# Four graph layers on one core: TensorE's loop over chunks in the attention layer written out, its numerators one tile behind the denominators, and slots of tau given back by their own readers

## The chip, the cores and the metric

The kernel runs on one core of a Trainium2 chip. The metric is the device time of one execution in microseconds (us), lower being better. TensorE is called PE in the profile (PEld is its weight load), VectorE is DVE, ScalarE is ACT, GpSimd is POOL, and SyncE, which issues most DMAs, is SP. All data is float32, and a float32 matrix product appears in the trace as two passes, each a weight load and a MATMUL.

## The reference

Four graph layers run one after the other over x (4096 nodes, 128 features) and a 4096 x 4096 adjacency matrix, each with a residual and a layer norm. The layer that the change touches is the third, an attention with four heads of 32 features:

```python
h_prime = (x @ weight.T).reshape(n, heads, f_out)
alpha_src = jnp.sum(h_prime * att_src, axis=-1)
alpha_dst = jnp.sum(h_prime * att_dst, axis=-1)
C = alpha_src[None, :, :] + alpha_dst[:, None, :]
adj_t = adj_matrix.T[..., None]
tau = adj_t * jnp.exp(jnp.maximum(0.2 * C, C))
tau_sum = jnp.sum(tau, axis=1, keepdims=True)
att_weights = tau / tau_sum
z = jnp.einsum('mnh,nhf->mhf', adj_t * att_weights, h_prime)
return z.reshape(n, heads * f_out) + bias
```

So the denominator of a node and head is the sum over neighbours of tau, and the numerator the sum of tau times the adjacency times h_prime.

## The kernel before

The layers are numbered 0 to 3; the attention is layer 2. The output nodes are cut into 8 chunks of 512 (NCH, CH). In layer 2 a chunk goes through 32 tiles of 128 neighbours (NT), numbered nt. A tile's adjacency, 128 x 512, lies in a ring of four blocks of four tiles each, which SyncE loads with one DMA of 1 MB a block. Each engine has a program of its own, in a fixed order written out by hand, and they meet at semaphores. On every engine the first chunk of layer 2 stands by itself and a hardware loop (Fori) runs over later ones: on TensorE (line 645) over chunks 1 to 6, with chunk 7 written behind it, on ScalarE over chunks 1 to 6 as well, and on VectorE, POOL and SyncE over chunks 1 to 7.

For each tile:

- VectorE (l2_chunk, from line 1285) makes tau for the four heads, one operation a head in the order 3, 2, 1, 0, from a bank of PSUM (which holds the exponentials of the chunk's nodes), a column of weights and the adjacency. tau has four slots (NTAU). Head 3, and head 2 in odd tiles, are made as a mask ("masked"), with their weights moved into TensorE's operands.
- POOL (square, line 349) multiplies heads 0 to 2 (0 and 1 in odd tiles) of tau by the adjacency, in one instruction at L356, into a slot of tau2.
- ScalarE squares masked heads of tau into tau2 (l2_square_masked, line 897) and the adjacency of the next tile into a_sq (l2_square_a, line 890).
- TensorE (l2_den, l2_low_sums and l2_num, lines 568 to 620) adds up three groups of four products: the denominators of the four heads into bank 5, "lower sums" that correct for the masked heads into bank 7 and bank 5, and the numerators into bank 4. The four products of a group lie in four column groups of the array and run side by side. The numerators' last product signals l2_mult.

One l2_mult per tile tells four engines that a tile is done with: VectorE waits for that of four tiles before it overwrites a slot of tau, POOL and ScalarE before they overwrite a slot of tau2 and a_sq, and SyncE before it loads a ring block again. VectorE's wait is

```python
if not (first and nt < NTAU):
    dve.wait_ge(l2_mult, c * NT + (nt - NTAU + 1))
```

The tail of a chunk (division, layer norm, projection for layer 3) is worked off during the next one, at tile numbers fixed in the text of each engine: l2_tail_low, l2_tail_numerators, l2_transpose and l2_project on TensorE (tiles 2, 6, 16 and 18), l2_invert, l2_combine, l2_aggregate, l2_scale and l2_keep_h on VectorE (tiles 6, 11, 12, 15 and 20), and on ScalarE l2_take (line 860, tile 0), which copies the denominators (bank 5), the lower sums (bank 7) and the numerators (bank 4) out of PSUM, and the rest at tiles 13 to 17. The small statistics of the norm lie in a corner of bank 6. TensorE also prepares the next chunk at tiles 21, 23, 25 and 27 (l2_spread, one product each), from which ScalarE makes the exponentials (L759) and, in l2_live, copies them into banks 0 to 3 as VectorE's last tile of the chunk frees them.

Of the kernel before, what the change touches and what calls it, by code (L numbers as in the profile page):

```python
# [15 lines left out]
NT = N // P  # L16
CH = 512
NCH = N // CH
# [7 lines left out]
NTAU = 4  # L26
# [18 lines left out]
def half_masked(nt):  # L45

    return nt % 2 == 1


def masked_squares(nt):  # L50

    return sum(1 + half_masked(i) for i in range(nt + 1))


# [23 lines left out]
def gnn_layers_kernel(nc, adjT, adj, x_nat, x_T, wpack, cpack, rpack, out):  # L78
# [5 lines left out]
    with ctx:  # L84
# [3 lines left out]
        def sem(name):  # L88
            return ctx.enter_context(nc.semaphore(name))
# [82 lines left out]
        def sum_bank(c):  # L172
# [34 lines left out]
                "xT_staged", "x_kept", "h_product", "h_kept"))  # L207
        l2_den_taken, l2_low_taken, l2_consts, l2_a_sq, l2_c_sq, l2_den_tr, l2_rden = (
            sem("l2_" + n) for n in ("denominators_taken", "low_taken", "constants", "a_squared", "c_squared",
                                     "denominators_transposed", "denominators_inverted"))  # L210
# [171 lines left out]
        def _(pe):  # L382
# [185 lines left out]
            def l2_den(c, nt, tail):  # L568

                flags = dict(start=(nt == 0), stop=(nt == NT - 1))  # L570
                slot = nt % NTAU
                if tail and nt == 0:
                    pe.wait_ge(l2_den_taken, c)
                pe.wait_ge(l2_tau, (c * NT + (nt + 1)) * HEADS)
                for h in range(HALF):
                    mm(bank[5][h * FO:h * FO + 1, :], en[:, nt, h:h + 1], tau[:, slot, h, :], **flags)  # L576
                mm(bank[5][HALF * FO:HALF * FO + 2, :], wd_h[:, nt, :], tau[:, slot, HALF, :], **flags)  # L577
                mm(bank[5][MASKED * FO:MASKED * FO + 3, :], wd_m[:, nt, :], tau[:, slot, MASKED, :],  # L578
                   start=(nt == 0), stop=False)

# [41 lines left out]
            def l2_chunk(c, tail, prepare):  # L622
                for nt in range(NT):
                    l2_den(c, nt, tail)
                    l2_low_sums(c, nt, tail)
                    l2_num(c, nt, tail)
                    if tail and nt == 2:
# [16 lines left out]
            l2_chunk(0, tail=False, prepare=True)  # L644
            with pe.Fori(1, NCH - 1) as c:
                l2_chunk(c, tail=True, prepare=True)
            l2_chunk(NCH - 1, tail=True, prepare=False)
            l2_tail_low(NCH - 1)
            l2_tail_numerators(NCH - 1)
# [29 lines left out]
        def _(act):  # L679
# [180 lines left out]
            def l2_take(c):  # L860
                act.wait_ge(l2_low, c + 1)
                fn(agg2[:, :], bank[5], ACT.Copy).then_inc(l2_den_taken, 1)
                fn(low[:, :], bank[7], ACT.Copy).then_inc(l2_low_taken, 1)
                act.wait_ge(l2_mult, (c + 1) * NT)
                fn(agg[:, :], bank[4], ACT.Copy).then_inc(l2_acc_taken, 1)
# [39 lines left out]
            def l2_chunk(c, tail, prepare, first=False):  # L905
                l2_square_a(c, 0, first)
                for nt in range(NT):
# [5 lines left out]
                    if nt < NT - 1:  # L913
                        l2_square_a(c, nt + 1, first)
                    if tail and nt == 13:
                        l2_rstd_seed(c - 1)
# [51 lines left out]


            l2_take(NCH - 1)  # L970
            seed(0, 0, fresh=True)
            seed(0, 2, fresh=True)
# [15 lines left out]
        def _(dve):  # L988
# [296 lines left out]
            def l2_chunk(c, tail, first=False):  # L1285
                for nt in range(NT):
                    if nt % TPB == 0:
                        block_loaded(dve, 2, c, nt // TPB)
                    if not (first and nt < NTAU):
                        dve.wait_ge(l2_mult, c * NT + (nt - NTAU + 1))  # L1290
                    a = ring[:, nt // TPB % RING, nt % TPB, :]
                    for i, h in enumerate(HEAD_ORDER):
                        if nt == 0:
                            dve.wait_ge(l2_v, c * HEADS + (i + 1))
                        if tail and nt == 12 and i == HEADS - 1:
                            o.settle()

                        v.scalar_tensor_tensor(out=tau[:, nt % NTAU, h, :], in0=bank[h], scalar=wn[:, nt, h:h + 1],  # L1298
# [153 lines left out]
```

## Time and profile before

| | |
|---|---|
| median of 3 runs | 1675.54 us |
| lowest and highest | 1672.66 and 1678.0 us |
| the profiled execution | 1675.7 us |
| its span, first to last instruction | 1673.9 us |
| TensorE's mean granted clock, share of full speed | 0.972 |
| TensorE, VectorE, ScalarE, POOL busy | 1540.0, 1487.4, 1016.8, 871.9 us |

The profile shows one execution. Busy times are per engine; an engine's idle time is listed with what ended it, as the semaphores tell ("released by"). A stretch that waited for nothing the trace shows is called "issue". The 1.8 us between the span and the execution's own time lie around the first and last instruction.

### The profile page before, as it was taken

To read this page: it belongs to the slowest core of one execution; us is meant where nothing else is said; L and a number is where in the kernel's file an instruction comes from. 1 tells how busy PE (TensorE), PEld (TensorE's weight loads), DVE (VectorE), ACT (ScalarE), POOL (GpSimd) and SP (SyncE) were. 2 spreads that over 40 slices of the span, in tenths; PEclk is the share of its full clock that TensorE was granted. 3 is DMA by queue.
4 is the path that set the end of the run, shared out by engine and by line. 5 is a ranking of instruction groups with operands and counts; after the bars stand their busy time and mean duration, and the time that the engine had idled before them with its cause. 6 is when DMAs were issued, how large, how long until landed. Compare 5 with 4: busy or idle time off the path is not lost. (4 is left out here: it accounts for less than half of the span.)

```text
span 1673.9 us, 24852 instructions
## 1 busy us (share of the span) xinstructions
PE 1540.0 (92%) x8502; PEld 584.7 (35%) x8502; DVE 1487.4 (89%) x2080; ACT 1016.8 (61%) x1224; POOL 871.9 (52%) x303
## 2 busy tenths in 40 slices
PE   7999998999999779998998989989899995988887
PEld 3444444444444322322322222232222222433333
DVE  5788888899999789898997979989899998999996
ACT  1000006999999755655555555546556548999995
POOL 0010011111111279999898989989899992111210
PEclk9999999999999879999999999999999997999999
DMA  9778788888888512222221222222122224777661
GB/s 385 249 284 280 275 284 306 312 336 330 323 314 320 209 73 77 102 79 100 76 88 65 101 77 88 89 77 101 68 86 101 86 92 194 277 263 270 263 269 45
DMA packets 43864, 310.32 MB, mean 185 GB/s; under 512 B 4993, under 2 KB 4994, under 8 KB 6658
## 3 DMA queue, kind: packets, MB, share of 16 engines
q1 hardware_dynamic: 39026, 273.91, 44.6%
q10 hardware_dynamic: 4752, 35.13, 5.2%
q8 instruction: 70, 1.15, 0.3%
q14 instruction: 16, 0.13, 0.0%
HBM read 273.37 MB, written 35.65 MB: 185 GB/s over the span
## 5 line engine op out<-in xcount | busy, mean ns | idle before, releaser
L356 POOL TENSOR_TENSOR work<-work,ring 128x1536 f32<-128x1536 f32 (+1 forms) x256 | 745.0, 2946 | 52.2 <-DVE work L1298 52.0
L1298 DVE SCALAR_TENSOR_TENSOR work<-ps,wn,ring 128x512 f32<-128x512 f32 x1024 | 680.4, 742 | 57.5 <-PE ps L619 57.2
L619 PE MATMUL ps<-work,gat 128*32 128x512 f32 x1280 | 274.7, 606 | 13.9 <-POOL work L356 13.9
L589 PE MATMUL ps<-work,gat 128*32 128x512 f32 x512 | 266.6, 603 | 20.1 <-issue 13.3
L576 PE MATMUL ps<-work,en 128*1 128x512 f32 x1024 | 270.1, 600 | 13.3 <-DVE work L1298 13.3
L619 PE MATMUL ps<-work,wp 128*32 128x512 f32 x512 | 267.2, 604 | 0.0
L601 PE MATMUL ps<-ring,wd_a 128*3 128x512 f32 x512 | 266.4, 602 | 0.0
L578 PE MATMUL ps<-work,wd_m 128*3 128x512 f32 x512 | 265.2, 600 | 0.0
L577 PE MATMUL ps<-work,wd_h 128*2 128x512 f32 x512 | 265.2, 600 | 0.0
L666 PE MATMUL ps<-work,xt 128*128 128x512 f32 x512 | 228.6, 601 | 27.2 <-ACT work L953 25.4
L900 ACT ACTIVATE work<-work 128x512 f32<-128x512 f32 x256 | 161.1, 629 | 140.2 <-DVE work L1298 138.9
L405 PE MATMUL ps<-ring,xa 128*128 128x512 f32 x512 | 230.1, 606 | 7.8 <-DMA ring<-in_adjT_dram 7.3
L405 PE MATMUL ps<-ring,xb 128*128 128x512 f32 x512 | 229.2, 599 | 8.4 <-ACT agg L792 8.4
L342 POOL TENSOR_TENSOR xa<-stage,bc 128x512 f32 x8 | 38.3, 4783 | 256.2 <-DVE stage L1065 256.2
L338 POOL COPY xb<-stage 128x512 f32 x8 | 22.3, 2783 | 247.9 <-DVE stage L1065 247.9
L666 PEld LDWEIGHTS ps<-work,xt 128*128 128x128 f32 x512 | 95.7, 191 | 155.4 <-issue 125.4
L405 PEld LDWEIGHTS ps<-ring,xa 128*128 128x128 f32 x512 | 97.5, 194 | 123.6 <-issue 113.8
L1110 DVE TENSOR_TENSOR work<-work,ring 128x2048 f32<-128x2048 f32 x56 | 130.2, 2325 | 10.9 <-DMA ring<-in_adjT_dram 9.6
L405 PEld LDWEIGHTS ps<-ring,xb 128*128 128x128 f32 x512 | 96.3, 192 | 122.8 <-issue 122.6
L370 POOL TENSOR_TENSOR t<-xt,sdg 128x512 f32 (+1 forms) x8 | 21.6, 2698 | 219.8 <-DVE ve L1046 195.4
L593 PE MATMUL ps<-work,attd 128*32 128x512 f32 x256 | 131.0, 593 | 0.0
L619 PE MATMUL ps<-work,t 128*32 128x512 f32 x256 | 130.7, 592 | 0.0
(207 smaller groups left out, 2857.4 us busy)
## 6 DMA issues: line engine op xcount, KB each, us to landing
ring<-in_adjT_dram SPq DMA_DIRECT2D x160, 1024.0 KB, 4.9
ring<-in_adj_dram SPq DMA_DIRECT2D x64, 1024.0 KB, 4.8
s_kept<-work ACTq DMA_DIRECT2D x32, 1024.0 KB, 5.6
work<-s_kept SPq DMA_DIRECT2D x32, 1024.0 KB, 4.8
out_dram<-stage SPq DMA_DIRECT2D x8, 256.0 KB, 5.4
xt<-in_x_T_dram ACTq DMA_DIRECT2D x1, 1536.0 KB, 8.1
xa<-in_x_nat_dram SPq DMA_DIRECT2D x1, 1024.0 KB, 13.5
wp<-in_wpack_dram SPq DMA_DIRECT2D x1, 704.0 KB, 16.1
```

Of the source, the lines that this page charges most:

```text
L356: nc.gpsimd.tensor_tensor(tau2[:, nt % NTAU, 0:k, :], tau[:, nt % NTAU, 0:k, :], a.unsqueeze(1).broadcast_to([P, k, CH]), ALU.mult).then_i ...
L405: last = mm(bank[0], x[:, jt * P:(jt + 1) * P], ring[:, b % RING, t, :], start=(jt == 0), stop=(jt == NT - 1))
L576: mm(bank[5][h * FO:h * FO + 1, :], en[:, nt, h:h + 1], tau[:, slot, h, :], **flags)
L577: mm(bank[5][HALF * FO:HALF * FO + 2, :], wd_h[:, nt, :], tau[:, slot, HALF, :], **flags)
L578: mm(bank[5][MASKED * FO:MASKED * FO + 3, :], wd_m[:, nt, :], tau[:, slot, MASKED, :], start=(nt == 0), stop=False)
L589: mm(bank[7][0:FO, :], g_m, tau2[:, slot, MASKED, :], **flags)
L593: mm(bank[7][2 * FO:3 * FO, :], neg_h[:, nt // 2 * FO:(nt // 2 + 1) * FO], tau2[:, slot, HALF, :], start=False, stop=(nt == NT - 1))
L601: last = mm(bank[5][MASKED * FO:MASKED * FO + 3, :], wd_a[:, nt, :], a, start=False, stop=(nt == NT - 1))
L619: last = mm(bank[4][h * FO:(h + 1) * FO, :], g, tau2[:, slot, h, :], **flags)
L666: last = mm(sum_bank(c), xt[:, jt * P:(jt + 1) * P], inv[:, b, t * CH:(t + 1) * CH], start=(jt == 0), stop=(jt == NT - 1))
L900: fn(tau2[:, slot, MASKED, :], tau[:, slot, MASKED, :], ACT.Square).then_inc(l2_c_sq, 1)
L1298: v.scalar_tensor_tensor(out=tau[:, nt % NTAU, h, :], in0=bank[h], scalar=wn[:, nt, h:h + 1], in1=a, op1=ALU.mult, op0=ALU.is_lt if h == M ...
```

## The change

TensorE's loop over chunks 1 to 6 becomes a Python loop, so that its instructions are written out chunk after chunk. The numerators of a tile are multiplied after the denominators and lower sums of the next one; those of a chunk's last tile come in tile 0 of the next chunk, and after the last chunk by themselves. The last denominator product of each tile signals a new semaphore, l2_den_read. VectorE waits, ahead of a tile, for the denominators and for ScalarE's squares of the tile that had the slot (four tiles before), and ahead of the tile's second operation for POOL's square of that tile; it no longer waits for the numerators. ScalarE's copy of the numerators leaves l2_take and stands one step later in tile 0, behind the square of tile 1's adjacency.

```diff
--- before.py
+++ after.py
@@ -50,6 +50,11 @@
 def masked_squares(nt):
 
     return sum(1 + half_masked(i) for i in range(nt + 1))
+
+
+def squares_before(nt):
+
+    return masked_squares(nt - 1) if nt > 0 else -sum(1 + half_masked(i) for i in range(nt, 0))
 
 
 class Order:
@@ -205,8 +210,8 @@
                 "d_spread", "v_next", "v_live", "tau", "squared_pool", "low_complete", "tile_multiplied",
                 "acc_taken", "tail_transposed", "variance", "rstd_seed", "rstd", "normed", "transposed",
                 "xT_staged", "x_kept", "h_product", "h_kept"))
-        l2_den_taken, l2_low_taken, l2_consts, l2_a_sq, l2_c_sq, l2_den_tr, l2_rden = (
-            sem("l2_" + n) for n in ("denominators_taken", "low_taken", "constants", "a_squared", "c_squared",
+        l2_den_read, l2_den_taken, l2_low_taken, l2_consts, l2_a_sq, l2_c_sq, l2_den_tr, l2_rden = (
+            sem("l2_" + n) for n in ("denominators_read", "denominators_taken", "low_taken", "constants", "a_squared", "c_squared",
                                      "denominators_transposed", "denominators_inverted"))
         s_sel = sem("selections")
 
@@ -576,7 +581,7 @@
                     mm(bank[5][h * FO:h * FO + 1, :], en[:, nt, h:h + 1], tau[:, slot, h, :], **flags)
                 mm(bank[5][HALF * FO:HALF * FO + 2, :], wd_h[:, nt, :], tau[:, slot, HALF, :], **flags)
                 mm(bank[5][MASKED * FO:MASKED * FO + 3, :], wd_m[:, nt, :], tau[:, slot, MASKED, :],
-                   start=(nt == 0), stop=False)
+                   start=(nt == 0), stop=False).then_inc(l2_den_read, 1)
 
             def l2_low_sums(c, nt, tail):
 
@@ -623,7 +628,10 @@
                 for nt in range(NT):
                     l2_den(c, nt, tail)
                     l2_low_sums(c, nt, tail)
-                    l2_num(c, nt, tail)
+                    if nt > 0:
+                        l2_num(c, nt - 1, tail)
+                    elif tail:
+                        l2_num(c - 1, NT - 1, tail)
                     if tail and nt == 2:
                         l2_tail_low(c - 1)
                     if tail and nt == 6:
@@ -642,9 +650,10 @@
             pe.wait_ge(l2_consts, 1)
             pe.wait_ge(s_sel, 1)
             l2_chunk(0, tail=False, prepare=True)
-            with pe.Fori(1, NCH - 1) as c:
+            for c in range(1, NCH - 1):
                 l2_chunk(c, tail=True, prepare=True)
             l2_chunk(NCH - 1, tail=True, prepare=False)
+            l2_num(NCH - 1, NT - 1, True)
             l2_tail_low(NCH - 1)
             l2_tail_numerators(NCH - 1)
             l2_transpose(NCH - 1)
@@ -861,6 +870,8 @@
                 act.wait_ge(l2_low, c + 1)
                 fn(agg2[:, :], bank[5], ACT.Copy).then_inc(l2_den_taken, 1)
                 fn(low[:, :], bank[7], ACT.Copy).then_inc(l2_low_taken, 1)
+
+            def l2_take_numerators(c):
                 act.wait_ge(l2_mult, (c + 1) * NT)
                 fn(agg[:, :], bank[4], ACT.Copy).then_inc(l2_acc_taken, 1)
 
@@ -912,6 +923,8 @@
                         l2_take(c - 1)
                     if nt < NT - 1:
                         l2_square_a(c, nt + 1, first)
+                    if tail and nt == 0:
+                        l2_take_numerators(c - 1)
                     if tail and nt == 13:
                         l2_rstd_seed(c - 1)
                     if tail and nt == 15:
@@ -968,6 +981,7 @@
 
 
             l2_take(NCH - 1)
+            l2_take_numerators(NCH - 1)
             seed(0, 0, fresh=True)
             seed(0, 2, fresh=True)
             sense(0, 0)
@@ -1286,14 +1300,18 @@
                 for nt in range(NT):
                     if nt % TPB == 0:
                         block_loaded(dve, 2, c, nt // TPB)
-                    if not (first and nt < NTAU):
-                        dve.wait_ge(l2_mult, c * NT + (nt - NTAU + 1))
+                    free = not (first and nt < NTAU)
+                    if free:
+                        dve.wait_ge(l2_den_read, c * NT + (nt - NTAU + 1))
+                        dve.wait_ge(l2_c_sq, c * masked_squares(NT - 1) + squares_before(nt - NTAU + 1))
                     a = ring[:, nt // TPB % RING, nt % TPB, :]
                     for i, h in enumerate(HEAD_ORDER):
                         if nt == 0:
                             dve.wait_ge(l2_v, c * HEADS + (i + 1))
                         if tail and nt == 12 and i == HEADS - 1:
                             o.settle()
+                        if free and i == 1:
+                            dve.wait_ge(l2_sq_g, c * NT + (nt - NTAU + 1))
 
                         v.scalar_tensor_tensor(out=tau[:, nt % NTAU, h, :], in0=bank[h], scalar=wn[:, nt, h:h + 1],
                                                in1=a, op1=ALU.mult,
```

## Rows read from the trace of the kernel before

**Rows 1.** Order of time (start us, us, engine, line): both ends of layer 2.

```profile
597.67 49.82 POOL L356 TENSOR_TENSOR work<-work,ring 128x1536 f32<-128x1536 f32 x17 [11.02 <-DVE work L1298]
...
1352.73 31.04 POOL L356 TENSOR_TENSOR work<-work,ring 128x1536 f32<-128x1536 f32 x10 [0.23 <-DVE work L1298]
...
1383.82 0.62 PE L619 MATMUL ps<-work,gat 128*32 128x512 f32 x2 [1.58 <-POOL work L356]
```

**Rows 2.** Costs by line: busy us, mean ns | idle us before, released by.

```profile
L356 POOL TENSOR_TENSOR work<-work,ring 128x1536 f32<-128x1536 f32 (+1 forms) x256 | 745.0, 2946 | 52.2 <-DVE work L1298 52.0
L1298 DVE SCALAR_TENSOR_TENSOR work<-ps,wn,ring 128x512 f32<-128x512 f32 x1024 | 680.4, 742 | 57.5 <-PE ps L619 57.2
```

**Rows 3.** Busy us (instructions) of each engine in chunks 1 to 7, by stretch.

```profile
core 0: us, PE busy (x) PEld busy (x) DVE busy (x) ACT busy (x) POOL busy (x), PEclk, DMA share, GB/s
685.63:779.40 93.77, 92.83 (x812) 28.21 (x808) 89.64 (x148) 55.04 (x101) 93.09 (x33) 1.00 0.26 91
779.40:879.72 100.32, 94.96 (x812) 27.93 (x808) 89.74 (x148) 55.35 (x101) 92.92 (x33) 0.97 0.24 85
879.72:981.87 102.15, 95.21 (x812) 28.06 (x808) 89.74 (x149) 55.35 (x101) 92.92 (x33) 0.97 0.23 83
981.87:1084.10 102.23, 95.37 (x812) 28.09 (x808) 89.73 (x148) 55.33 (x101) 92.91 (x33) 0.97 0.24 84
1084.10:1183.67 99.57, 94.33 (x812) 28.61 (x808) 89.74 (x149) 55.34 (x101) 92.89 (x33) 0.98 0.24 86
1183.67:1283.49 99.82, 93.97 (x812) 27.80 (x808) 89.64 (x148) 55.35 (x101) 92.83 (x33) 0.98 0.25 85
1283.49:1376.20 92.71, 90.28 (x816) 27.34 (x812) 89.49 (x148) 53.32 (x96) 91.87 (x33) 1.00 0.27 93
```

**Rows 4.** Order of time, VectorE, chunks 2 and 3.

```profile
849.76 29.05 DVE L1298 SCALAR_TENSOR_TENSOR work<-ps,wn,ring 128x512 f32<-128x512 f32 x44
879.72 10.63 DVE L1298 SCALAR_TENSOR_TENSOR work<-ps,wn,ring 128x512 f32<-128x512 f32 x16 [0.91 <-PE ps L619]
898.12 2.73 DVE L1298 SCALAR_TENSOR_TENSOR work<-ps,wn,ring 128x512 f32<-128x512 f32 x4 [7.78 <-PE ps L619]
...
919.71 2.73 DVE L1298 SCALAR_TENSOR_TENSOR work<-ps,wn,ring 128x512 f32<-128x512 f32 x4 [0.37 <-PE ps L619]
```

**Rows 5.** POOL in order of time, chunk 3 and the edge of chunk 7.

```profile
900.93 5.82 POOL L356 TENSOR_TENSOR work<-work,ring 128x1536 f32<-128x1536 f32 x2 [5.29 <-DVE work L1298]
...
927.96 29.13 POOL L356 TENSOR_TENSOR work<-work,ring 128x1536 f32<-128x1536 f32 x10 [2.17 <-DVE work L1298]
...
1258.95 63.79 POOL L356 TENSOR_TENSOR work<-work,ring 128x1536 f32<-128x1536 f32 x22 [0.25 <-DVE work L1298]
1323.35 29.14 POOL L356 TENSOR_TENSOR work<-work,ring 128x1536 f32<-128x1536 f32 x10 [0.61 <-DVE work L1298]
```

**Rows 6.** TensorE in order of time at the edges of chunks 3 and 7.

```profile
888.53 0.60 PE L576 MATMUL ps<-work,en 128*1 128x512 f32 x2 [1.24 <-DVE work L1298]
...
894.32 1.06 PE L589 MATMUL ps<-work,gat 128*32 128x512 f32 x1 [4.75 <-issue]
...
1290.91 0.60 PE L576 MATMUL ps<-work,en 128*1 128x512 f32 x2
...
1291.77 1.02 PE L589 MATMUL ps<-work,gat 128*32 128x512 f32 x2
...
1292.42 0.59 PE L601 MATMUL ps<-ring,wd_a 128*3 128x512 f32 x1
```

**Rows 7.** Busy time by stretch, behind chunk 3's edge; columns as in rows 3.

```profile
894.30:899.50 5.20, 5.18 (x25) 1.75 (x29) 1.38 (x3) 1.22 (x2) 1.34 (x1) 0.50 0.01 3
```

**Rows 8.** ScalarE in order of time at the edge of chunk 7.

```profile
1291.23 0.60 ACT L865 ACTIVATE agg<-ps 128x512 f32<-128x512 f32 x1
1291.71 0.64 ACT L895 ACTIVATE t<-ring 128x512 f32<-128x512 f32 x1
```

**Rows 9.** TensorE in order of time, a spread in chunk 3.

```profile
958.93 1.13 PE L454 MATMUL ps<-xt,wd 128*128 x2
```

## The prediction

> **What bounds the kernel now.** I read the costs by line first, then the busy time by chunk, then POOL's and VectorE's order in time, and last TensorE where one chunk passes into the next.
>
> The change touches layer 2 alone, 786 us of the 1673.9: from POOL's first square at 597.7 to 1352.73 + 31.04 = 1383.8, where POOL's last square ends and TensorE's last numerators, which had waited 1.58 us for it, start [rows 1]. In the costs by line [rows 2], POOL's squares (L356) fill 745.0 us of that stretch. Their idle time is 52.2 us, all of it waiting for VectorE's tau (L1298); the 11.02 ahead of the first square [rows 1] is start-up, so some 41.2 us lie inside. VectorE's own idle time at L1298, 57.5 us, is nearly all put down to numerators on TensorE (L619), that is, to slots of tau that had not come back [rows 2]. POOL is never late for lack of its own speed; it is starved.
>
> The table by chunk says where [rows 3]. In each of chunks 1 to 6 POOL has 92.8 to 93.1 us of work, VectorE 89.6 to 89.7, whatever the chunk's length; the length is 93.77 in chunk 1, 92.71 in chunk 7, and 100.32, 102.15, 102.23, 99.57 and 99.82 in chunks 2 to 6. Chunk 1 is the first pass through TensorE's hardware loop and chunk 7 stands behind it; chunks 2 to 6 are the five that are entered by jumping back. In the order of time VectorE makes four tiles of such a chunk (879.72, 16 operations), fills the four slots and then waits 7.78 us until 898.12 [rows 4]. POOL runs dry behind it: 5.29 and then 2.17 us in chunk 3, while at chunk 7 its squares run through the edge for 63.79 us, and the next gap is 0.61 [rows 5].
>
> TensorE at the two kinds of edge: in chunk 3 the first denominators start at 888.53, after 1.24 us idle, and the products of the next group only at 894.32, after 4.75 us idle that nothing in the trace releases ("issue"). In chunk 7, in the same code without a jump, 1290.91 is followed by 1291.77 [rows 6]. Behind the hole the clock is at its lower level: granted 0.50 (1.2 GHz of 2.4) from 894.3 to 899.5, and one product takes 1.06 us where it otherwise takes 0.59 [rows 6, 7]. That stretch of 5.2 us does 2.6 us of work. So an edge costs 1.24 + 4.75 + 2.6 = 8.6 us on TensorE; of it 6 to 9 reach the chunk's length.
>
> **The change, part by part.** The sum is made against the profiled execution, 1675.7 us, 0.2 above the median of the three runs (1675.54).
>
> Loop written out. Five jumps back go, with the hole and the slow clock behind each. What is late next is POOL, whose work per chunk (92.9) is the longest of the engines'. If chunks 2 to 6 became as chunk 1, they would take 5 x 93.77 = 468.9 instead of 504.1: 35.2 less. If POOL never waited in any chunk, all 41.2 would go. A written-out chunk must still be brought in; chunks 1 and 7 show no hole at their edges, so I cost that at nothing, and at the ends at the hole itself (the second rival).
>
> By a rule of the Trainium skill (Advanced Engine Details and Errata, section Control Flow Timing) a compare-and-branch takes about 108 ns. By it alone, as an estimate, five jumps are worth 0.5 us and the time would stay at 1675; the trace's 4.75 us differs and decides here.
>
> Numerators one tile behind. Four products in two passes move past the next tile's denominators and lower sums, two groups of 0.86 us (1290.91 to 1291.77 [rows 6]). TensorE's queue now waits for POOL's square of the tile before, which is ready sooner. Who waits for the numerators sees them 1.7 us later: POOL for a slot of squares (the numerators of four tiles back, three squares of 2.9 us to spare, 745.0 / 256), ScalarE for a slot of squared adjacency, SyncE for a ring block that holds four tiles and is needed twelve tiles later, and the first three reloads for layer 3. All are covered; if the cover went, each tile would pay at most those 1.7 us. At the end of the layer the last numerators follow directly, as now: nothing.
>
> ScalarE's copy of the numerators. It moves behind the square of the next tile's adjacency and waits for numerators that TensorE now makes after the new chunk's first two groups. Behind it in ScalarE's queue stand tile 1's two squares, for which TensorE's second lower sums wait. From chunk 7's edge [rows 6, 8]: the adjacency square now starts at 1291.71, and the first lower sums stand 0.65 us for it (1291.77 to 1292.42 in the other column groups). With one copy fewer ahead it starts at 1291.23 and the sums at about 1291.9: 0.5 gained. Then numerators to 1293.6, copy, two squares to about 1295.3, denominators done at 1294.5: 0.9 lost. Net 0.4 us of TensorE's per edge, bounds -0.5 and +0.9. TensorE has at least 32 x 3 x 0.86 = 82.6 plus four spreads of 1.13 [rows 9] to do in a chunk, 87.1, and fits into 93.77 with the tails [rows 3]; the 0.4 hides behind POOL or just shows.
>
> Slots by their readers. VectorE no longer waits for numerators but for denominators and ScalarE's square ahead of a tile, and ahead of its second operation for POOL's square of four tiles back. That removes up to one group (0.86) from the way of a slot and so the small starvings of chunk 7 (0.61). It adds two waits a tile, 64 a chunk. 44 operations over eleven tiles take 29.05 us, 0.66 each [rows 4], so a satisfied wait shows no cost; a wait that blocked shows 0.37 at the least of these rows (919.71). I take 0, with 0.37 as the other end: VectorE's 89.7 leaves some 3 us a chunk as cover, 0.05 us for each added wait. The added signal on the last denominators rides on an existing product: nothing.
>
> Sum. I take 93.2 us for each of chunks 1 to 6, POOL's 92.9 and 0.3 of the edge's 0.4. Chunks 2 to 6: 504.1 - 466.0 = 38.1 less; chunk 1: 0.6 less; chunks 0 and 7, which POOL fills already, nothing. 1675.7 - 38.7 = **1637.0 us**.
>
> **Rivals.** First, TensorE becomes the bound. For it: chunk 1, with no jump, was 93.77 and TensorE busy 92.83 of it [rows 3]. At 93.77 plus the 0.9 lost at the edge a chunk takes 94.7, 1.5 over mine: + 9 over six chunks, 1646. Against it: POOL was hardly idle in chunk 1 (93.09 busy), so its length shows POOL's speed.
>
> Second, the change does not do what it says: the hole is no matter of the loop, or written-out code pays it as well. Then the five holes stay and only small gaps go, 1675. For it: nothing in the trace names what releases TensorE there. Against it: chunks 1 and 7 pass the same instructions and waits without it.
>
> Third, half of the gain is lost on VectorE's own loop, which stays a loop and grows by 64 waits. If its jump then costs what TensorE's did (1.24 + 4.75 = 6.0 us), a chunk is 89.7 + 6.0 = 95.7, 2.5 over mine in six edges: 1652. Against it: VectorE's edge shows 0.91 us now, released by TensorE [rows 4]. The Trainium skill has a rule that speaks for it (Runtime: NRT & Kernel Launch, section Instruction fetch mechanics): a taken branch whose target lies outside the part of the code that the engine holds forces a fetch. The trace agrees for TensorE's loop with 4.75 us; whether VectorE's longer body gets there no row shows.
>
> Fourth, slower: the waits in VectorE's stream cost what a blocked one does. VectorE then sets the pace with 89.7 + 64 w; it decides from w = 0.16 us, where that reaches the present mean of chunks 1 to 6, 99.6. At 0.37 a chunk is 113.4: 13.8 more in six chunks and 20.7 in the last, 1779. Against it: the 29.05 us run, which has eleven waits in it and no sign of them.
>
> **How the numbers follow.** Forecast 0.80, first rival 0.10, second 0.03, third 0.04, fourth 0.03. Low end: all 41.2 go, 1634.5, less the 2.9 between the median and the lowest run: 1631. High end: the first rival's 1646 and 2 of the same spread, 1648; third, second and fourth lie outside. What a measurement here can tell from no change is 0.3%, 5.0 us. Faster by more: forecast, first and third rival, 0.94; within: 0.03; slower: 0.03.
>
> **What would show it.** No idle time of 4 to 5 us put to "issue" at TensorE's L589 line; granted clock of the layer near 1.00; chunks 2 to 6 between 92.9 and 93.8 us, like chunk 1; POOL's idle time at its squares down from 52 to about 13 us; VectorE's waits at the tau line now ended by POOL, its own edge unchanged; POOL's last square near 1345 us. The forecast is wrong if POOL is idle over 1 us per chunk while TensorE is busy throughout (first rival), if a hole of some 6 us stands at VectorE's edge (third), or if VectorE's operations come more than 0.66 us apart inside a run (fourth).

## The result, and the profile after

The kernel after takes 1626.69 us (median of 4 runs, 1625.57 to 1628.5) beside 1674.1 for the kernel before on the same chip: ratio 0.9715, 95% interval 0.9694 to 0.9736. The forecast was 1637.0 within 1631 to 1648: the gain has the right sign and cause, and is 10 us larger than said, outside the range. Its profiled execution took 1628.5 us, 1.8 above the median.

The costs by line of the kernel after, the two rows that answer to [rows 2], and TensorE's lower sums:

```profile
L361 POOL TENSOR_TENSOR work<-work,ring 128x1536 f32<-128x1536 f32 (+1 forms) x256 | 741.4, 2936 | 11.0 <-DVE work L1316 11.0
L1316 DVE SCALAR_TENSOR_TENSOR work<-ps,wn,ring 128x512 f32<-128x512 f32 x1024 | 678.4, 742 | 17.5 <-ACT ps L867 14.8
L594 PE MATMUL ps<-work,gat 128*32 128x512 f32 x512 | 262.5, 594 | 6.3 <-ACT work L914 6.3
```

POOL's idle time, 52.2 us before, is the 11.0 of the start and nothing else. VectorE still waits 17.5 us, but no longer for numerators: 14.8 of it are for ScalarE (L867), which brings the next chunk's bank. The order of time shows POOL's 256 squares as one row, beside [rows 1]:

```profile
594.84 741.35 POOL L361 TENSOR_TENSOR work<-work,ring 128x1536 f32<-128x1536 f32 x256 [11.03 <-DVE work L1316]
```

From POOL's first square to its last it is 741.35 us, where it was 1383.77 - 597.67 = 786.10: 44.75 of the 47.2 us between the two profiled executions lie here. The busy time by chunk (chunks 0, 2 and 7; columns as in [rows 3], a chunk being counted from VectorE's first tau of it to its first of the next):

```profile
591.94:681.32 89.38, 83.75 (x712) 21.09 (x716) 84.73 (x129) 48.45 (x83) 86.48 (x30) 0.96 0.21 72
774.28:867.24 92.96, 92.06 (x816) 27.52 (x812) 89.47 (x148) 54.51 (x101) 92.96 (x34) 1.00 0.27 92
1239.10:1330.00 90.90, 89.73 (x828) 27.25 (x823) 89.37 (x148) 53.66 (x97) 90.90 (x32) 1.00 0.29 104
```

Chunks 1 to 6 take 92.96 or 92.97 us each, five of which were 99.6 to 102.2. POOL is busy in all of it, TensorE in 92.06, at a granted clock of 1.00. At the edge of chunk 3, where [rows 6] had a hole of 4.75 us, TensorE in order of time:

```profile
876.80 0.59 PE L582 MATMUL ps<-work,wd_h 128*2 128x512 f32 x1
878.28 0.62 PE L594 MATMUL ps<-work,gat 128*32 128x512 f32 x1 [0.89 <-ACT work L914]
```

What is left is 0.89 us, released by ScalarE's square of tile 1, which stands behind the copy of the numerators in its queue.

### The profile page after: what moved, and what is told of

Same layout as the page of the kernel before. It is cut to its first block, busy times and chain, and to the rows that moved or that the text cites. A ratio compares the mean times of both kernels' runs of the same rounds, so it can differ in the third digit from the quotient of the medians.

```text
span 1626.7 us, 24587 instructions
## 1 busy us (share of the span) xinstructions
PE 1521.0 (94%) x8502; PEld 580.1 (36%) x8502; DVE 1486.2 (91%) x2080; ACT 1011.7 (62%) x1224; POOL 868.3 (53%) x303
## 4 chain that ended last, share of the span: by engine, by line
PE 64%; DVE 17%; ACT 10%; issue 7%; DMA 1%; ACTq 1%; POOL 1%; DVEq 0%; SPq 0%
PE ps L410 15%; PE ps L624 12%; PE ps L581 12%; PE ps L594 11%; PE ps L675 5%; DVE ring L1371 3%; DVE work L1316 2%; ACT work L749 2%; DVE ring L1378 2%; PE ps L459 2%; DVE work L1187 2%; ACT work L743 2%; DVE work L1379 1%; DVE work L1192 1%; ACT work L753 1%
## 5 line engine op out<-in xcount | busy, mean ns | idle before, releaser
L361 POOL TENSOR_TENSOR work<-work,ring 128x1536 f32<-128x1536 f32 (+1 forms) x256 | 741.4, 2936 | 11.0 <-DVE work L1316 11.0
L1316 DVE SCALAR_TENSOR_TENSOR work<-ps,wn,ring 128x512 f32<-128x512 f32 x1024 | 678.4, 742 | 17.5 <-ACT ps L867 14.8
L581 PE MATMUL ps<-work,en 128*1 128x512 f32 x1024 | 265.8, 595 | 7.9 <-DVE work L1316 7.9
L624 PE MATMUL ps<-work,gat 128*32 128x512 f32 x1280 | 265.5, 593 | 4.7 <-POOL work L361 4.6
L594 PE MATMUL ps<-work,gat 128*32 128x512 f32 x512 | 262.5, 594 | 6.3 <-ACT work L914 6.3
L606 PE MATMUL ps<-ring,wd_a 128*3 128x512 f32 x512 | 262.3, 594 | 0.0
L624 PE MATMUL ps<-work,wp 128*32 128x512 f32 x512 | 261.7, 593 | 0.0
L906 ACT ACTIVATE t<-ring 128x512 f32<-128x512 f32 x128 | 80.6, 630 | 114.5 <-PE ps L624 114.4
```

The source lines that it names most:

```text
L361: nc.gpsimd.tensor_tensor(tau2[:, nt % NTAU, 0:k, :], tau[:, nt % NTAU, 0:k, :], a.unsqueeze(1).broadcast_to([P, k, CH]), ALU.mult).then_i ...
L594: mm(bank[7][0:FO, :], g_m, tau2[:, slot, MASKED, :], **flags)
L606: last = mm(bank[5][MASKED * FO:MASKED * FO + 3, :], wd_a[:, nt, :], a, start=False, stop=(nt == NT - 1))
L624: last = mm(bank[4][h * FO:(h + 1) * FO, :], g, tau2[:, slot, h, :], **flags)
```

## The experiments

The first theory was the prediction's: the jumps back of TensorE's loop starve POOL, and the other parts are worth little. Its rivals grew with the runs.

### The parts, one at a time

**e1: the loop written out alone.** Before, with

```diff
-            with pe.Fori(1, NCH - 1) as c:
+            for c in range(1, NCH - 1):
```

> The kernel before with TensorE's loop over chunks 1 to 6 written out and nothing else. Theory A (the jumps back carry the gain; what is left are POOL's small waits for slots): chunks 2 to 6 become as chunk 1 was, 93.8 us, the chunk edges without a hole, some 0.7 us of idle time at POOL per chunk, 1674 - 35 = 1639 us. Theory B (the early return of slots of tau carries as much as the loop): POOL idle by 2 us or more per chunk and 1650 us or more.

Measured 1635.48, ratio 0.9757 (0.9739 to 0.9776). The costs by line:

```profile
L356 POOL TENSOR_TENSOR work<-work,ring 128x1536 f32<-128x1536 f32 (+1 forms) x256 | 744.8, 2970 | 17.1 <-DVE work L1298 17.0
```

POOL's first and last run:

```profile
592.06 127.42 POOL L356 TENSOR_TENSOR work<-work,ring 128x1536 f32<-128x1536 f32 x44 [11.03 <-DVE work L1298]
...
1311.89 31.00 POOL L356 TENSOR_TENSOR work<-work,ring 128x1536 f32<-128x1536 f32 x10 [0.25 <-DVE work L1298]
```

POOL's stretch, from its first square to the end of its last, is 750.8 us. This one line carries 35.3 of the 44.75 us; two small starvings a chunk are left (0.24 and 0.64, as [rows 5] shows them at chunk 7).

**e2: all but that.** After, with the same two lines exchanged the other way.

> The changed kernel with TensorE's hardware loop over chunks 1 to 6 put back; numerators one tile behind and slots by their readers stay. Theory A: the hole of 6 us and the slow clock behind it come back in five chunks, TensorE needs 91.4 + 8.6 = 100 us a chunk and is the bound, 1665 to 1674 us. Theory B: VectorE and POOL, no longer waiting for numerators at the edge, work through the hole with what they have in four slots; chunks of 94 to 96 us, 1640 to 1650 us.

Measured 1645.84, ratio 0.9814 (0.9791 to 0.9837); POOL's stretch is 757.0. That is theory B. The rest of the change, with the loop kept, is worth 29.1 us, and the parts overlap. TensorE at the edge of chunk 3, each row with an idle time:

```profile
876.59 0.60 PE L581 MATMUL ps<-work,en 128*1 128x512 f32 x2 [0.94 <-DVE work L1316]
...
879.80 0.59 PE L606 MATMUL ps<-ring,wd_a 128*3 128x512 f32 x1 [1.32 <-issue]
...
882.97 0.62 PE L594 MATMUL ps<-work,gat 128*32 128x512 f32 x1 [0.86 <-ACT work L914]
```

The hole is there, but 1.32 us long, the clock stays at 1.00, and POOL is idle for 12.2 us inside the layer (23.2 less the 11.0 of the start) where it was for 41.2. Not all of the 29.1 is the order of the work: the loop also lies at another place in the code, which e11 to e16 show to have a price of its own. With the jumps cheap in both kernels (e15 and e16, below) the rest of the change is worth 9.5 us of POOL's stretch, 750.8 against 741.35.

**e3: numerators one behind, slots not given back by their readers.** After, with VectorE waiting for the numerators again:

```diff
...
-                        dve.wait_ge(l2_den_read, c * NT + (nt - NTAU + 1))
-                        dve.wait_ge(l2_c_sq, c * masked_squares(NT - 1) + squares_before(nt - NTAU + 1))
+                        dve.wait_ge(l2_mult, c * NT + (nt - NTAU + 1))
...
-                        if free and i == 1:
-                            dve.wait_ge(l2_sq_g, c * NT + (nt - NTAU + 1))
```

> The changed kernel, written out and with numerators one tile behind, but VectorE waits for the numerators of four tiles back again (no signal on the denominators, no wait for ScalarE's or POOL's squares). Theory A: a slot comes back up to 2.6 us after POOL's square, within the 8.7 us that POOL has in hand; POOL waits a little in the tails, 1630 to 1640 us. Theory B: numerators one tile behind without the slots' return are worse than in place, over 1645 us.

Measured 1647.8, ratio 0.9824 (0.9805 to 0.9843), theory B, 12 us behind e1; POOL's stretch is 763.0. VectorE's waits, by line:

```profile
L1313 DVE SCALAR_TENSOR_TENSOR work<-ps,wn,ring 128x512 f32<-128x512 f32 x1024 | 680.9, 741 | 40.9 <-PE ps L624 40.6
```

VectorE waits 40.6 us for numerators, where it waited 22.4 in e1. Numerators one behind cost, as long as VectorE waits for them.

**e4: slots by their readers, numerators in place.** After, with

```diff
-                    if nt > 0:
-                        l2_num(c, nt - 1, tail)
-                    elif tail:
-                        l2_num(c - 1, NT - 1, tail)
+                    l2_num(c, nt, tail)
...
```

> The changed kernel, written out and with slots given back by their readers, but each tile's numerators directly behind its own denominators and lower sums. Theory A: POOL is the bound and TensorE's order doesn't matter much, POOL idle under 3 us in the layer, 1626 to 1632 us. Theory B: TensorE waits for POOL in each tile, falls behind in the tiles with tails and spreads and becomes the bound, 1640 us or more.

Measured 1632.68, ratio 0.9745 (0.9725 to 0.9765). POOL's first and last run:

```profile
593.43 156.51 POOL L361 TENSOR_TENSOR work<-work,ring 128x1536 f32<-128x1536 f32 x54 [11.04 <-DVE work L1312]
...
1308.39 31.03 POOL L361 TENSOR_TENSOR work<-work,ring 128x1536 f32<-128x1536 f32 x10 [0.23 <-DVE work L1312]
```

POOL's stretch is 746.0, with 0.24 us of gap left a chunk; the time is 0.7 above the range of theory A. ScalarE's copy stays at its new place here. In this order the stretch goes 786.1, 750.8 (written out), 746.0 (slots), 741.35 (numerators behind): 35.3 + 4.8 + 4.65.

### What bounds the kernel after

**e5: POOL relieved.** After, with POOL making two heads in every tile (`k = 2`), and head 2's numerators of even tiles made of head 1's product; the third product of the even tiles is left out.

> The changed kernel with POOL relieved: it multiplies two heads in every tile instead of three in even ones, and the numerators of head 2 in even tiles are made of head 1's product (so that part of the result isn't computed). POOL's work falls from 92.7 to 32 x 2.39 = 76.5 us a chunk. Theory A (POOL alone is the bound of the changed kernel, TensorE's own need is next at about 91.5): chunks of 91 to 92 us, some 1 us less in each of eight, 1615 to 1622 us, TensorE without idle time. Theory B (the loop through VectorE, ScalarE and TensorE at the chunk edges is what holds 92.96): no change, 1625 to 1628 us.

Measured 1625.07, ratio 0.9708 (0.9684 to 0.9731), 3.9 below e7's 1628.94 on the same chip. By line, and the busy time of chunk 2:

```profile
L361 POOL TENSOR_TENSOR work<-work,ring 128x1024 f32<-128x1024 f32 x256 | 615.6, 2405 | 133.0 <-DVE work L1316 108.9
...
768.15:861.11 92.96, 92.07 (x816) 27.49 (x810) 89.47 (x149) 54.52 (x101) 76.41 (x33) 1.00 0.26 92
```

With 126 us less work on POOL, chunks 1 to 6 stay at 92.96, as in theory B: TensorE's 92.07 and its 0.89 at the edge. The 3.9 us come from outside these chunks. The first rival's mechanism is real, and stands right behind POOL.

**e8: TensorE's wait at the edge removed.** After, with ScalarE's copy of the numerators behind tile 1's squares:

```diff
                     if tail and nt == 0:
                         l2_take(c - 1)
+                    if tail and nt == 1:
+                        l2_take_numerators(c - 1)
...
-                    if tail and nt == 0:
-                        l2_take_numerators(c - 1)
```

> After, with ScalarE's copy of the last numerators moved from tile 0 of the next chunk to tile 1, behind that tile's squares; nothing is left out. Theory A: in the kernel after, TensorE waits 0.89 us at each chunk edge for the squares of tile 1 because this copy of 1.97 us stands ahead of them; without it TensorE needs about 92.1 us a chunk and POOL's bare rate of 92.67 is next: chunks of 92.97 become 92.67, about 2 us in all, 1626 to 1628. Theory B: the chunk of 92.97 is POOL's alone: no change in the chunk, 1628 to 1630.

Measured 1628.92, ratio 0.974 (0.9721 to 0.9759). The one wait of TensorE that comes to over 1 us in layer 2 (us in total, times, longest), and POOL's squares:

```profile
PE ps L624 <- POOL work L361: 9.1, 19, 1.2
...
595.01 741.60 POOL L361 TENSOR_TENSOR work<-work,ring 128x1536 f32<-128x1536 f32 x256 [11.03 <-DVE work L1316]
```

The 6.3 us for ScalarE are gone, and chunks 1 to 6, counted by VectorE, are 92.67 to 92.74 long, as theory A has it; POOL's run is 741.60, one row again. The time is theory B's: in the kernel after, TensorE's 92.97 only eats VectorE's lead over POOL, which sets the end with 2.90 us a square. Either engine alone can be relieved for little.

**e9, e10: a share of POOL's work to VectorE,** without and with e8's edit. Head 2's product of tiles 8 and 24 is made on VectorE:

```diff
-                    k = 2 if half_masked(nt) else 3
+                    k = 2 if half_masked(nt) or nt in GIVEN else 3
...
+                        v.tensor_tensor(tau2[:, given, HALF, :], tau[:, given, HALF, :],
+                                        ring[:, (nt - 1) // TPB % RING, (nt - 1) % TPB, :], ALU.mult)\
+                            .then_inc(l2_sq_v, 1)
```

> After, with VectorE making head 2's product of tiles 8 and 24 of each chunk in place of POOL, one tile later (two instructions of about 0.70 us on VectorE, about 2.2 us a chunk off POOL); nothing is left out. Theory A (TensorE with its wait at the edge sets 92.97 a chunk, as when POOL was relieved of all third heads): chunks stay at 92.97, only chunks 0 and 7 and the end get shorter, 1624 to 1627. Theory B (POOL sets the chunk): 92.97 becomes about 92.1, 1620 to 1622. If VectorE's share is too much: over 1630.

> After, with both: the copy of the last numerators at tile 1, and VectorE making head 2's product of tiles 8 and 24 of each chunk; nothing is left out. Theory A (TensorE and POOL both at the limit in the kernel after): chunks of 92.97 become about 92.1, TensorE's busy time, so 5 us in chunks 1 to 6 and about 4 in chunks 0 and 7 and at the end: 1619 to 1622. Theory B (another wait sets 92.97): as the one with VectorE's share alone, 1624 to 1627.

Measured 1671.78 (0.9984, 0.9965 to 1.0003) and 1669.56 (0.9988, 0.9971 to 1.0004): theories A and B fell, VectorE's share was too much, and the whole gain is lost. POOL in e9 by line, and VectorE by line and shape:

```profile
L363 POOL TENSOR_TENSOR work<-work,ring 128x1024 f32<-128x1024 f32 (+1 forms) x256 | 729.4, 2892 | 66.2 <-DVE work L1322 65.1
...
L1330 DVE TENSOR_TENSOR work<-work,ring 128x512 f32<-128x512 f32 x16 | 69.6, 4348 | 0.0
...
L1292 DVE TENSOR_TENSOR ps<-ps,rden 128x512 f32<-128x512 f32 x7 | 4.9, 699 | 0.2
```

The same operation on the same shape takes 699 ns with an operand in PSUM and 4348 with both in SBUF, both beside a POOL at work: 8.7 us a chunk on an engine that had 3.5 to spare. VectorE now sets the pace: it waits 1.0 us ahead of its taus, and POOL is idle for 66.2, of which 11.0 are the start's. I had priced it at 0.70 from the wrong row. The Trainium skill (SBUF — State Buffer, section Who interferes with whom) says that a VectorE instruction with two SBUF inputs contends with a GpSimd instruction that reads SBUF. The trace agrees, with 4348 beside 699; tau itself (742) has one operand in PSUM and shows nothing of it.

### Added waits, and the kernel after again

**e6.** After, with four more satisfied waits on VectorE in each tile from chunk 1 on, 128 a chunk, twice as many as the change adds.

> The changed kernel with four more waits per tile on VectorE, two ahead of each of its last two operations, for values that are there long before (128 more in a chunk of layer 2, from chunk 1 on). Theory A (a satisfied wait is free or covered by POOL): within 3 us of the changed kernel. Theory B (each costs VectorE 0.05 us or more): VectorE goes over 96 us a chunk and sets the pace, 1645 us or more.

Measured 1629.75, ratio 0.9728 (0.9703 to 0.9754), POOL's run 741.52. Satisfied waits on VectorE cost nothing that shows: the last 44 operations of chunk 3 take 29.05 us with them and without. The fourth rival has no ground.

**e7.** The kernel after, unchanged, on that chip.

> The changed kernel once more, unaltered, beside the kernel before on the same chip. Theory A (layer 2 is fixed by POOL's 741 us, and what layers 0 and 1 take swings by 3 us from execution to execution whatever the kernel): 1625 to 1629 us, layer 2 again 741 us in the trace. Theory B (the written-out kernel is also faster ahead of layer 2): POOL's first square again over 2 us earlier than in the kernel before.

Measured 1628.94, ratio 0.9732 (0.9708 to 0.9756), POOL's run 741.18: 45.1 us of gain, practically layer 2's 44.75.

### Is it the jump, or where the loop lies?

e2's hole (1.32) was so much shorter than that of before (4.75), for the same jump, that the jump itself came in question. TensorE's compare-and-branch at the loop's line in the kernel before (instructions of one line: ns minimum / median / maximum; the smallest is the one that falls through), and the queue that brings instructions:

```profile
L645 PEldq COMPARE_BRANCH  x6: 83/3342/3721, 784.3 to 1288.4; - x6
```

```profile
q8 instruction: 70, 1.15, 0.3%
```

**e11: chunk 1 peeled off.** Before, with chunk 1 written out ahead of the loop, which keeps chunks 2 to 6.

```diff
-            with pe.Fori(1, NCH - 1) as c:
+            l2_chunk(1, tail=True, prepare=True)
+            with pe.Fori(2, NCH - 1) as c:
```

> Before, with TensorE's loop over chunks 2 to 6 in place of 1 to 6 and chunk 1 written out ahead of it; nothing is left out. One jump back fewer, and the loop's body at another place in the code. Theory A (a fixed price at each jump, about 7 us in chunks after the first jump): four jumps for five, 1674 less 7 to 8: 1666 to 1667.5. Theory B (the price hangs on where in the code the loop lies, so that the second hole is of another length): under 1664 or over 1670. The two pieces of a jump, 3.3 to 3.7 us for the branch and 5.8 us after 16 instructions, are read from the trace either way.

Measured 1637.52, ratio 0.9797 (0.9775 to 0.982). One jump of five was taken away and nearly all that e1 gains came back. The same two rows:

```profile
L646 PEldq COMPARE_BRANCH  x5: 83/215/215, 873.3 to 1248.4; - x5
```

```profile
q8 instruction: 31, 0.51, 0.1%
```

That is theory B. The four jumps that are left take 215 ns, no hole follows, and no instruction packet moves from 873 to 1249 us.

**e12, e13, e14: the same loop, moved in the code.** 320 or 480 waits for a semaphore long set stand ahead of TensorE's layer 2 (two waits make one instruction):

```diff
+            for _ in range(320):
+                pe.wait_ge(s_ident, 2)
             pe.wait_ge(l1_xt_kept, NCH)
```

> Before, with 320 waits for a semaphore long set ahead of TensorE's layer 2: 160 more instructions ahead of the loop, whose body, order and jumps stay as they were; nothing is left out. In the trace of before the body is 1706 instructions and starts about 2698 instructions into TensorE's code. Theory A (the price of a jump hangs on where the body lies: if code is fetched in pieces of 256 instructions, 62 packets of 1.02 MB in layer 2, the body touches 8 such pieces in before, and 7 where chunk 1 was peeled off, and only 7 are held): with 160 more it touches 7; the jump takes 0.2 us in place of 3.3, the rows of instruction packets fall silent between the jumps, and the time is 1636 to 1640 though all five jumps are made. Theory B (what made the peeled kernel fast was that one jump was gone or that chunk 1 was written out): 1672 to 1679.

> Before, with 480 of the same waits ahead of the loop: 240 instructions, so that the body starts at about 2938 and touches 8 pieces of 256 again. Theory A (place): jumps of 3.3 us and the time of before, 1672 to 1679, although the kernel differs from the one with 320 waits in their number alone. Theory B (the waits themselves, or any filler, help): as with 320.

> After, with TensorE's loop over chunks 1 to 6 kept as a loop of the hardware and the 320 waits ahead of it (the body is 1707 instructions; without the waits it starts at about 2682 and touches 8 pieces of 256, with them at about 2842 and 7). Nothing is left out. Theory A (place): the written-out loop gives nothing that place does not give, the jump takes 0.2 us, chunks of 92.97 us, 1627 to 1631, as after. Theory B (a loop of the hardware costs by being one): 1642 to 1648, as with the loop kept and no filler.

Measured 1647.39 (0.9834, 0.9814 to 0.9854), 1680.01 (1.0035, 1.002 to 1.0051) and 1639.72 (0.9796, 0.9779 to 0.9814). Place matters: e12 and e13 differ in the number of waits alone, and in time by 33 us. Some 8 of these are the waits' own, once: in e13 the 238 that the trace holds run until 609.8, 108 ns apart, and POOL starves 10.9 us in chunk 0 (2.8 in e12). The times of e12 and e14 fit neither theory. The jumps still take 3.3 to 3.9 us in all three, so my count of pieces was wrong. The jumps of e12 and e13, and e13's waits:

```profile
L647 PEldq COMPARE_BRANCH  x6: 83/3609/3904, 784.9 to 1259.9; - x6
L647 PEldq COMPARE_BRANCH  x6: 83/3499/3637, 793.2 to 1292.8; - x6
L642 PEldq EVENT_SEMAPHORE  x238: 51/51/51, 584.0 to 609.8; - x119
```

The records of TensorE behind a jump give the count anew: in before the hole comes after 19 instructions of the body, in e13, with 240 more, after 35. If code comes in pieces of 256 instructions, 240 forward is 16 back, which fits. So does the queue: the 1.15 MB in 70 packets are 16.4 KB each, 64 B for each of 256 instructions, and e11, whose body lies 1620 instructions further on than before's, moves 31 packets where e15 below, with 60, moves 25: 1560 instructions for 6 packets, 260 each. From the 19 and the 35, each kernel's first piece follows.

**e15, e16: seven pieces.** The filling that makes the body of 1706 (1707) instructions touch 7 pieces instead of 8: 120 waits in before, 150 in after with its loop kept.

> Before, with 120 waits (60 instructions) ahead of TensorE's layer 2; nothing is left out. What the traces of before and of the fillings of 160 and 240 instructions show: the second hole comes after 19 instructions of the body in before, after 35 with 240 more (16 more, as pieces of 256 instructions give), and not at all with 160 more; the peeled kernel moved the body by 1620 (4972 less 3352). So before's body has 19 instructions in its first piece, and with 1706 in all touches 8 pieces; the peeled one 191 and 7; the filling of 160 gave 115 and 8. Theory A (7 pieces are held, 8 are fetched anew at each jump): with 60 more the first piece has 215, 7 pieces: jumps of 0.2 us, no packets between the jumps, 1634 to 1639. Theory B (the peeled kernel's loop was held for another reason, and place only decides the second hole): jumps of 3.3 to 3.9 us without the second hole, 1644 to 1649, as with 160 more.

> After, with TensorE's loop over chunks 1 to 6 kept as a loop and 150 waits (75 instructions) ahead of it; nothing is left out. With the loop kept and no filling the hole came after 35 instructions; 75 more leave 216 in the first piece, and 1707 touch 7 pieces. Theory A (7 pieces are held): jumps of 0.2 us, chunks of 92.97 us, 1626 to 1630, as with the loop written out. Theory B (a jump costs its 3.3 us wherever the body lies): 1636 to 1641, as with the filling of 160.

Measured 1639.28 (0.9784, 0.9765 to 0.9802; 0.3 above theory A's range) and 1628.3 (0.972, 0.9703 to 0.9737): theory A, both. The jumps in e15, the jumps and POOL's run in e16:

```profile
L647 PEldq COMPARE_BRANCH  x6: 76/210/215, 782.6 to 1251.4; - x6
L655 PEldq COMPARE_BRANCH  x6: 76/210/215, 780.1 to 1244.9; - x6
```

```profile
596.80 741.35 POOL L361 TENSOR_TENSOR work<-work,ring 128x1536 f32<-128x1536 f32 x256 [11.02 <-DVE work L1318]
```

POOL's run is to the hundredth that of the loop written out. Counted from the records, the chunk being the time from jump to jump. The instructions in the first piece are read in before, e13 and e2, where the hole shows them, and worked out in the others:

| kernel | body in first piece | pieces | jump us | chunk us |
|---|---|---|---|---|
| before | 19 | 8 | 3.3 to 3.7 | 99.6 to 102.2 |
| before, e13 | 35 | 8 | 3.4 to 3.6 | 98.8 to 101.5 |
| before, e12 | 115 | 8 | 3.6 to 3.9 | 94.8 to 95.2 |
| before, e11 | 191 | 7 | 0.21 | 93.8 |
| before, e15 | 215 | 7 | 0.21 | 93.8 |
| after with loop, e2 | 35 | 8 | 3.3 to 3.9 | 95.6 to 96.1 |
| after with loop, e14 | 131 | 8 | 3.5 to 3.8 | 94.1 to 94.4 |
| after with loop, e16 | 216 | 7 | 0.21 | 93.0 |

Two prices stand apart: 1.3 us a chunk for a jump that must fetch (95.1 against 93.8), and more where the first piece is so short that TensorE runs out of it before the second is there: 4.5 to 7.1 in before against e12, 1.5 to 1.8 in e2 against e14. What holds the body in place is shown only as far as this: every body here has 1706 or 1707 instructions, so 7 pieces is the same as some 170 instructions or more in the first one. No run tells the number of pieces from the place where the body starts, since no body of another length was tried.

## Where the prediction was right, and where it was wrong

**What bounds, and the holes.** POOL was starved by what lay behind TensorE's five jumps: e1, e15 and the profile after bear it out. The second rival, that written-out code pays the hole too, fell with e1: the code is brought in while it runs, 56 packets for 70, with no hole at an edge. "Of it 6 to 9 reach the chunk's length" came out about so: between POOL's first squares, chunks 2 to 6 were 6.9 to 9.5 us longer before than after. "Five jumps back go, with the hole": true of this pair, but the hole is not the jump's own. It comes with a body that touches one piece too many, which the trace of before had in two rows that I did not read, the branch of 3.3 us and the 70 packets. With 60 idle instructions ahead of the loop the same five jumps cost 0.2 us each.

**What the two rules gave.** The compare-and-branch of about 108 ns (the Trainium skill, Advanced Engine Details and Errata, section Control Flow Timing) lies between the 76 to 83 ns of one that falls through and the 215 at most of one whose target is held; by a fetch it is 3.3 us or more. The other page that I cited (the Trainium skill, Runtime: NRT & Kernel Launch, section Instruction fetch mechanics) gives TensorE 2048 instructions, filled in blocks of 256, and lets a branch out of a window of two such blocks wait for a fetch. The runs agree on the block and on the fetch, and differ on what is held: 7 blocks were held, without a packet between the jumps, and 8, which would be 2048 instructions, were not. I had weighed that page only as a rival for VectorE's loop, where nothing of the kind shows, and not as the account of TensorE's hole.

**The step that failed: the sum.** Three terms of it were mis-sized: "93.2 us for each of chunks 1 to 6", "chunks 0 and 7, which POOL fills already, nothing", and the low end, "all 41.2 go". POOL sets the end, so they are held against its own squares, 32 a chunk, from the first of one chunk to the first of the next. Chunks 1 to 6 went from 597.6 to 556.1 us, 41.5 less where I had 38.7: unbroken, POOL takes 92.7 a chunk and not 93.2. Chunk 0 was rightly put at nothing; in the kernel before its squares are part of an unbroken run of 44 (597.67, 127.40 us), and it takes 92.6 in both. Chunk 7 was not: 95.9 became 92.6, 3.2 less. POOL did not fill it, as [rows 3] shows with 91.87 of 92.71, and 0.8 of the 3.2 are that idle time. Another 2.1 are the last square of the layer. It and VectorE's first product of layer 3, before and after:

```profile
1379.35 4.41 POOL L356 TENSOR_TENSOR work<-work,ring 128x1024 f32<-128x1024 f32 x1
1376.27 5.28 DVE L1353 SCALAR_TENSOR_TENSOR ring<-ring 128x2048 f32<-128x2048 f32 x1
...
1333.85 2.34 POOL L361 TENSOR_TENSOR work<-work,ring 128x1024 f32<-128x1024 f32 x1
1330.01 8.34 DVE L1371 SCALAR_TENSOR_TENSOR ring<-ring 128x2048 f32<-128x2048 f32 x1
```

Both of them work on SBUF alone. Before, the square took 4.41 us beside that product; after, where VectorE starts the product earlier, the square takes 2.34 and the product is the slow one. The last square takes 4.4 us in e1 to e4 and in e9 to e15, and 2.3 to 2.6 where POOL's run is one row (after, e6, e7, e8, e16). Which of the two gives way, and why, was not tried.

So 41.2 us of idle time inside went, and the squares' busy time fell from 745.0 to 741.4 us, 3.6 more: 2.1 in the last one, 1.5 in the others, which now follow each other unbroken. Together that is 44.8, the 44.75 measured. A busy time with gaps and with a disturbed instruction in it was taken for the engine's floor.

**The rest of the 10 us.** Of the 10.3 us, 6.0 are these terms (2.8 and 3.2), and 1.8 is the distance of the median after from its profiled execution. The other 2.5 (47.2 less 44.75) lie outside layer 2: POOL's first square starts at 594.84 in place of 597.67, 2.8 earlier, and between 592 and 598 in the other kernels, whose code up to the end of layer 1 is the same. The kernel after itself came to 1626.69 and to 1628.94 (e7).

**Numerators, slots, copy.** "0.9 lost" at the edge is 0.89. I set 0.5 against it and let 0.3 reach the chunk. It is in the 92.97 that VectorE and TensorE show, but none of it reached POOL, as e8 shows. Behind the loop, slots by their readers were worth 4.8 us and the numerators' place 4.65 (e4), of which 2.1 is the last square again; I gave them no term of their own. In the other order the numerators behind cost 12 (750.8 to 763.0, e3), since VectorE waits for them, and the slots then give back 21.7: their prices hang on the order.

**Rivals.** The first is true as a second limit at 92.97 and not at 94.7 (e5). The third shows nothing: VectorE's edge of 1.97 us is released by ScalarE. The fourth fell with e6. Of what was to show, the waits of VectorE are ended by ScalarE and not by POOL, and POOL's last square ends at 1336.19, not near 1345.

No version beat the kernel after by more than its interval with the whole computation done. e16 equals it with a sixth of the loop's code.

## What to carry to other kernels

Where an engine idles behind a loop's jump with no releaser, look at the branch's own duration and at the packets of the instruction queue, and try a peeled pass or a few idle instructions ahead of the loop before writing it out: the price can lie in the place alone. Take an engine's floor from an unbroken run of its work and not from its busy time with gaps, look at its last instruction by itself, and when a starved engine is fed, look at once for the one that stands a third of a per cent behind it. Before work moves to another engine, price it from a row with its operands in the same memories.

## What was not expected of the hardware

A taken branch on TensorE took 0.21 us where the body of 1706 instructions touched 7 pieces of 256, and 3.3 to 3.9 us where it touched 8, with packets of instructions again in every pass. Why the second piece comes 8.0 to 9.7 us after the jump starts in before and 8.4 to 9.7 in e13, and 6.7 to 7.1 in e2, the runs don't say; this was not tried. Satisfied waits were free on VectorE (e6), but in a row on TensorE they came 108 ns apart for two. A VectorE product of two SBUF operands took 4.35 us beside a busy POOL, 6 times its duration with one in PSUM, while POOL's squares of three heads kept their 3.49 us (3497 ns in e9, 3487 after). At the end of the layer it was POOL's square that gave way, 4.41 us for 2.34.
